# Picked rows by products with the node table as weights, and two tiles turned per transposition, in a two-layer graph network kernel

## The chip, the cores and the metric

One core of a Trainium2 chip runs the kernel. The metric is the device time of one execution in microseconds. The kernel before took 3176.13 us (median of three runs, 3175.92 to 3198.59).

## What is computed

A graph of 6250 nodes with 64 features each and 200000 edges, sorted by their destination, goes through two networks. The first has three layers that gather by a log of sums of exponentials over the incoming edges. The second is the one that the change touches: one message per edge, made by a small perceptron from the row of the edge's source node and 17 edge attributes, summed per destination node, and an update of the nodes.

```python
msg_input = jnp.concatenate([node_feats[src], edge_sh, edge_radial], axis=-1)   # 64 + 9 + 8 columns
h = jax.nn.silu(msg_input @ W1 + b1)
h = jax.nn.silu(h @ W2 + b2)
messages = h @ W3 + b3
aggregated = jax.ops.segment_sum(messages, dst, num_segments=node_feats.shape[0])
update_input = jnp.concatenate([node_feats, aggregated], axis=-1)
gate = jax.nn.sigmoid(update_input @ G + gb)
u = jax.nn.silu(_layernorm(update_input @ U1 + ub1, ln1_g, ln1_b))
return node_feats + gate * _layernorm(u @ U2 + ub2, ln2_g, ln2_b)
```

## The kernel before

The first network runs up to about 1195 us of the profiled execution and is not touched. Its result, the node table `m_tab`, lies in HBM. Then comes the message stage, up to about 3057 us, and the end stage with the update of the nodes.

The message stage goes through 391 slots of 512 edges (`BE`; four tiles of 128 edges, `TB`). Slots are counted in laps of 15 (`LOOP`): lap 0 is written out, laps 1 to 25 are a loop on every engine, and the last lap has one slot, of three tiles. A slot takes these steps; a slot's number within its lap is k.

- **Rows.** POOL gathers the 512 source rows from `m_tab` into `m_rows` by four indirect transfers (`gather_rows`, line 663), edges on partitions. A slot's buffer is free when the slot 15 before it has been turned.
- **Turn.** PE transposes the four tiles of 128 x 64 into one bank of PSUM (`turn_rows`, line 950, semaphore `turn_done`), and ACT copies the 64 x 512 result into `m_msg` (`keep_turned`, line 1320, `turn_kept`). The 17 attributes of the edges are loaded by SP into the rows below it.
- **Products.** PE multiplies by W1 (`hidden_in`, line 972), ACT takes the first SiLU (line 1326), PE multiplies by W2 (`hidden_out`, line 979), ACT takes the second SiLU in place in PSUM (line 1331).
- **Sum.** DVE runs a masked scan over the 512 edges (`scan_slot`, line 2114), which adds up the messages of one destination. PE multiplies the scan by W3 (`rows_back`, line 987, eight instructions), ACT copies the rows out (`rows_out`, line 1338), SP stores them.

PE's order in iteration k is: turn of slot k, W1 of slot k-1, W2 of slot k-2, W3 of slot k-4. ACT's is: keep of slot k, first SiLU of k-1, second SiLU of k-2, rows out of k-4. So a slot's steps are spread over several iterations, and each engine has a slot's time to answer the other.

One slot of each lap in laps 1 to 25, k = 14 (`PICKED`), is not gathered by POOL. Its rows are picked on PE: DVE marks, for each of 49 blocks of 128 nodes, which edge has which node as its source (`mark_pick`, a table of ones and zeros in bf16, node on the partition, edge along the row), and PE multiplies these marks by the node table. The table was split beforehand into three bf16 parts of 64 columns whose sum is the fp32 value (`node_parts`, 49 x 3 x 64). The 49 blocks are taken in nine groups (`PICKS`: eight of six blocks, one of one block), in iterations k = 5 to 13, right behind the turn (`pick_rows`, line 960). In the kernel before, a tile's marks are the weights and the three parts (192 columns) move, so that each tile's rows come out with the edge on the partition and the three parts side by side. DVE adds the three parts into `m_rows` (`join_parts`, line 2101, ahead of the scan of slot 11), and at k = 14 PE turns these rows like gathered ones.

```python
PICKED = LOOP - 1
PICKS = [(a, min(6, J - a)) for a in range(0, J, 6)]
PICK_RING, PICK_BLOCKS, PICK_LAG = 3, 6, 5
```

After the last store, POOL gathers the sums of the nodes by 49 indirect transfers that add (line 678), and the end stage follows them.

Of the kernel before, what the change touches and what calls it, by code (L numbers as in the profile page):

```python
# [11 lines left out]
ALU = mybir.AluOpType  # L12
ACT = mybir.ActivationFunctionType
AX = mybir.AxisListType

P = 128
N_NODES, D, HID = 6250, 64, 128
# [5 lines left out]
TB = 4  # L23
# [89 lines left out]
def build(nc, x_in, dst_in, prev_in, first_in, src_in, src_row, rows_in, attr_in, w_in, v_in, out):  # L113
    with ExitStack() as ctx:
# [139 lines left out]
        back = [ps[:, SLOTS + k, :] for k in range(SLOTS)]  # L254
        m_turn, m_in = ps[0:D, 0, :], ps[:, 1, :]
        m_term = [ps[:, 2 + k, :] for k in range(TERM_RING)]
        m_pick = [ps[:, 3 + TERM_RING + n, 0:2 * PARTS * D].rearrange("p (t q d) -> p t q d", t=2, q=PARTS) for n in range(2)]
        m_back = [ps[:, 2 + TERM_RING, k * TB * D:(k + 1) * TB * D] for k in range(BACK_RING)]
# [428 lines left out]
        def _(pe):  # L687
# [252 lines left out]
            def turn_rows(s, k, lap, tiles_of=TB):  # L940

                if k == PICKED and not isinstance(lap, int):
                    pe.wait_ge(picked, lap)
                else:
                    pe.wait_ge(e1.gathered[k], DMA * (TB * lap + tiles_of))
                if not isinstance(lap, int) or s >= 1:
                    pe.wait_ge(e1.turn_kept, s)
                pe.sem_inc(alone, 1)
                for t in range(TB):
                    last = pe.transpose(m_turn[:, t * P:(t + 1) * P], m_rows[:, k, t, :], ident[:, :])  # L950
                last.then_inc(e1.turn_done, 1)

            def pick_rows(lap, n):

                pe.wait_ge(pick_ready, len(PICKS) * (lap - 1) + n + 2)
                pe.sem_inc(alone, 1)
                first, blocks = PICKS[n]
                for a in range(first, first + blocks):
                    for t in range(TB):
                        last = pe.matmul(ps[:, 3 + TERM_RING + t // 2, (t % 2) * PARTS * D:(t % 2 + 1) * PARTS * D],  # L960
                                         pick[:, n % PICK_RING, (a - first) * PICK_COLS + t * P:(a - first) * PICK_COLS + (t + 1) * P],
                                         node_parts[:, a, :, :].rearrange("p q d -> p (q d)"),
                                         start=a == 0, stop=a == J - 1, skip_group_check=True)
                last.then_inc(pick_used, 1)

# [34 lines left out]
            with pe.Fori(1, LAPS - 1) as i:  # L1000
                for k in range(LOOP):
                    s = LOOP * i + k
                    turn_rows(s, k, i)
                    if PICK_LAG <= k < PICK_LAG + len(PICKS):
# [80 lines left out]
        def _(act):  # L1085
# [231 lines left out]
            def keep_turned(s, k):  # L1317

                act.wait_ge(e1.turn_done, s + 1 + ROW_RING)
                act.activation(m_msg[0:D, k % ATTR_RING, :], m_turn, ACT.Copy).then_inc(e1.turn_kept, 1)  # L1320

# [27 lines left out]
            with act.Fori(1, LAPS - 1) as i:  # L1349
                for k in range(LOOP):  # L1350
                    s = LOOP * i + k
                    keep_turned(s, k)
                    first_silu(s - 1, (k - 1) % LOOP, True)
# [73 lines left out]
        def _(dve):  # L1427
# [669 lines left out]
            def join_parts(lap):  # L2097

                dve.wait_ge(pick_used, PICK_RING + len(PICKS) * lap)
                for n in range(2):  # L2100
                    last = dve.tensor_reduce(m_rows[:, PICKED, 2 * n:2 * n + 2, :], m_pick[n].rearrange("p t q d -> p t d q"), AX.X, ALU.add)
                last.then_inc(picked, 1)

# [24 lines left out]
            with dve.Fori(1, LAPS - 1) as i:  # L2128
                for k in range(LOOP):
                    if k == 0:  # L2130
                        know_pick(i)
                    if k == PICK_LAG + len(PICKS) - 3:
                        join_parts(i)
# [146 lines left out]
```

## Time and profile before

| What | Value |
|---|---|
| median of three runs | 3176.13 us |
| the profiled execution | 3190.82 us, its span 3189.1 us |
| PE busy | 2775.3 us, 87% of the span |
| PE weight loads busy | 2221.7 us, 70% |
| DVE busy | 1921.6 us, 60% |
| ACT busy | 1573.9 us, 49% |
| POOL busy | 1517.2 us, 48% (of the stretch from 1300 to 3000 us: 1285.7 us) |
| instructions of picks on PE | 4900, 452.4 us busy |
| transpositions of rows on PE | 1564, 248.8 us busy |
| indirect gathers of rows on POOL | 1463, 1392.6 us busy |

Busy times are shares of a span with several stages that have different limits; what a change in one stage does is read from that stage. The time between two of POOL's gathers is shown as idle with the releaser "issue", which is time in which the engine waited for nothing that the profile shows. Durations of matmuls are modelled from issue to the end of the pipeline, so what a group of them costs PE is read from the distance of their starts.

### The profile page before, as it was taken

The page shows a single profiled execution, that of the slowest core. Times are in us where ns is not written, and L with a number is a line of the kernel's source. Part 1 is how long each engine was busy: PE and PEld are TensorE (multiplying, and loading weights), DVE is VectorE, ACT ScalarE, POOL GpSimd, SP SyncE. Part 2 cuts the span into 40 slices and gives each one's busy share as a digit, 9 for nine tenths or more (in the row PEclk, how much of TensorE's full clock was granted, in tenths as well). Part 3 has the DMA queues.
Part 4 walks back from the last instruction along what each step waited for, and adds up shares of the span by engine and source line. Part 5 has one row for each costly group of instructions (what it writes and reads, how often), then busy time and mean ns, then how long its engine had stood idle before and what let it go on. Part 6 is the DMA issues. An engine that isn't in the chain of part 4 may idle for free.

```text
span 3189.1 us, 64692 instructions
## 1 busy us (share of the span) xinstructions
PE 2775.3 (87%) x21543; PEld 2221.7 (70%) x21543; DVE 1921.6 (60%) x2346; ACT 1573.9 (49%) x2603; POOL 1517.2 (48%) x1572
## 2 busy tenths in 40 slices
PE   4499999948999985899899999998999999999965
PEld 3377777748998973666677766666776766667654
DVE  5899999973444554455655555555555555555526
ACT  2488888833332223455444545544544554444434
POOL 4000000000000007777777777777777777777765
PEclk9999999979999986999999999999999999999976
DMA  3133333327988973445444445554445555445421
GB/s 109 61 141 161 141 161 141 161 121 294 369 326 350 356 263 84 110 123 127 124 115 123 121 120 125 126 121 115 123 121 119 120 129 122 120 118 124 121 48 30
DMA packets 216658, 477.08 MB, mean 150 GB/s; under 512 B 53932, under 2 KB 114910, under 8 KB 197601
## 3 DMA queue, kind: packets, MB, share of 16 engines
q1 hardware_dynamic: 159976, 422.33, 38.3%
q0 software_dynamic: 55632, 52.47, 10.5%
q10 hardware_dynamic: 1001, 1.66, 0.1%
q8 instruction: 28, 0.46, 0.1%
q14 instruction: 21, 0.17, 0.0%
HBM read 339.87 MB, written 136.41 MB: 149 GB/s over the span
## 4 chain that ended last, share of the span: by engine, by line
PE 39%; POOL 31%; issue 13%; DVE 11%; DMA 3%; ACT 1%; DVEq 1%; POOLq 0%; ACTq 0%
POOL arena L663 29%; PE ps L791 14%; PE ps L810 6%; PE ps L960 5%; PE ps L972 3%; PE ps L979 3%; PE ps L987 3%; DMA arena<-m_tab,m_idx 3%; DVE arena L1864 2%; POOL ybuf L678 2%; PE ps L950 2%; DVE stageT L1840 2%; PE ps L706 1%; PE ps L694 0%; POOL arena L604 0%
## 5 line engine op out<-in xcount | busy, mean ns | idle before, releaser
L663 POOL DMA_INDIRECT arena<-m_tab,m_idx x1463 | 1392.6, 952 | 1578.3 <-issue 1564.6
L2114 DVE TENSOR_TENSOR_SCAN arena<-arena,ps 128x512 f32<-128x512 f32 x391 | 500.4, 1280 | 852.5 <-ACT ps L1331 706.7
L987 PEld LDWEIGHTS ps<-weights,arena 128*128 128x128 f32 x3128 | 424.8, 197 | 203.5 <-issue 200.0
L1326 ACT ACTIVATE arena<-ps,weights 128x512 f32<-128x512 f32 x391 | 268.8, 688 | 556.9 <-PE ps L972 556.8
L791 PE MATMUL ps<-arena 128*128 128x195 bf16 (+1 forms) x4802 | 481.5, 248 | 32.5 <-DVE arena L1806 31.9
L791 PEld LDWEIGHTS ps<-arena 128*128 128x128 f16 x4802 | 416.9, 98 | 63.0 <-DVE arena L1806 32.1
L960 PE MATMUL ps<-ends,arena 128*128 128x192 bf16 x4900 | 452.4, 250 | 0.0
L972 PE MATMUL ps<-arena,weights 81*128 81x512 f32 x782 | 435.9, 641 | 0.0
L979 PE MATMUL ps<-arena,weights 128*128 128x512 f32 x782 | 425.6, 627 | 0.0
L960 PEld LDWEIGHTS ps<-ends,arena 128*128 128x128 bf16 x4900 | 420.8, 99 | 4.2
L987 PE MATMUL ps<-weights,arena 128*128 128x64 f32 x3128 | 403.2, 273 | 1.7 <-ACT arena L1338 1.7
L1193 ACT ACTIVATE arena<-ps 128x588 f16<-128x588 f32 (+1 forms) x539 | 346.6, 644 | 107.2 <-PE ps L810 97.7
L950 PE MATMUL ps<-ident,arena 128*64 128x128 f32 x1564 | 248.8, 284 | 172.8 <-DMA arena<-m_tab,m_idx 172.0
L2095 DVE TENSOR_SCALAR arena<-stage,node_no 128x3096 bf16<-128x3096 int16 (+1 forms) x225 | 368.9, 1640 | 0.0
L1864 DVE TENSOR_TENSOR arena<-arena 128x2352 bf16<-128x2352 f16 (+1 forms) x294 | 351.4, 1224 | 16.6 <-PE ps L810 16.6
L1320 ACT ACTIVATE arena<-ps 64x512 f32<-64x512 f32 x391 | 231.3, 592 | 215.4 <-PE ps L950 202.9
L950 PEld LDWEIGHTS ps<-ident,arena 128*64 128x64 f32 x1564 | 171.4, 126 | 190.3 <-issue 187.4
L1331 ACT ACTIVATE ps<-ps,weights 128x512 f32<-128x512 f32 x391 | 258.8, 662 | 87.9 <-PE ps L979 83.3
L979 PEld LDWEIGHTS ps<-arena,weights 128*128 128x128 f32 x782 | 158.5, 203 | 205.4 <-issue 204.6
L810 PE MATMUL ps<-arena 128*128 128x294 bf16 x1078 | 192.3, 297 | 34.3 <-DVE arena L1864 31.3
L791 PE MATMUL ps<-wide,arena 128*128 128x192 bf16 x2401 | 204.7, 247 | 6.6 <-DMA arena<-count_d 3.8
L791 PEld LDWEIGHTS ps<-wide,arena 128*128 128x128 f16 x2401 | 200.7, 99 | 7.4 <-issue 3.9
(269 smaller groups left out, 2265.1 us busy)
## 6 DMA issues: line engine op xcount, KB each, us to landing
arena<-count_d SPq DMA_DIRECT2D x98, 1568.0 KB, 8.4
arena<-keep_d SPq DMA_DIRECT2D x391, 256.0 KB, 4.0
count_d<-arena SPq DMA_DIRECT2D x49, 1568.0 KB, 5.1
scan_rows<-arena SPq DMA_DIRECT2D x391, 128.0 KB
arena<-m_tab,m_idx POOLq DMA_INDIRECT x1463, 3.4
arena<-attr_in SPq DMA_DIRECT2D x391, 34.0 KB
arena<-src_row SPq DMA_DIRECT2D x25, 258.0 KB
hT_d<-stageT ACTq DMA_DIRECT2D x12, 132.0 KB
```

The source lines that it names most:

```text
L663: pool.indirect_dma_start(m_rows[:, k, t, :], None, m_tab, bass.IndirectOffsetOnAxis(ap=m_idx[:, k, t:t + 1].bitcast(U32), axis=0))\
L791: last = pe.matmul(ps[:, bank, 0:rhs.shape[2]], blocks[block][:, a, :], rhs[:, a, :], start=(a == 0), stop=(a == J - 1), skip_group_check= ...
L810: last = pe.matmul(ps[:, bank, 0:WCOLS], hot_b[b][:, k % BATCH, :, i], hot_a[:, slot, k % UNIT, :, i], start=(i == 0), stop=(i == WT - 1))
L950: last = pe.transpose(m_turn[:, t * P:(t + 1) * P], m_rows[:, k, t, :], ident[:, :])
L960: last = pe.matmul(ps[:, 3 + TERM_RING + t // 2, (t % 2) * PARTS * D:(t % 2 + 1) * PARTS * D], pick[:, n % PICK_RING, (a - first) * PICK_C ...
L972: pe.matmul(m_in, W("W1"), m_msg[:, k % ATTR_RING, :], start=True, stop=True).then_inc(e1.in_done, 1)
L979: pe.matmul(m_term[k % TERM_RING], W("W2"), m_hid[:, k % HID_RING, :], start=True, stop=True).then_inc(e1.w2_done, 1)
L987: last = pe.matmul(m_back[k % BACK_RING][:, t * D:(t + 1) * D], m_scan[:, k % SCAN_RING, t * P:(t + 1) * P], W("W3"), start=True, stop=True)
L1193: act.activation(blocks[r][:, :, 2 * m * WD:2 * m * WD + 2 * wd].rearrange("p a (w d) -> p a w d", w=2), ps[:, two:two + 2, 0:wd * J].rear ...
L1864: dve.tensor_tensor(hot_a[:, u % HOT_SLOTS, 0:n, :, :], iota_w[:, :, :].unsqueeze(1).to_broadcast([P, n, WCOLS, WT]), keys, ALU.is_equal). ...
L2095: dve.tensor_scalar(of, src, node_no[:, first:first + 1], None, ALU.is_equal).then_inc(pick_ready, 1)
L2114: dve.tensor_tensor_scan(m_scan[:, k % SCAN_RING, :], m_mask[:, k % MASK_RING, :], m_term[k % TERM_RING], before, ALU.mult, ALU.add).then_ ...
```

## The change

Which operand of the picks moves is swapped. The node table's parts are now the weights, and all 512 edges of the slot's marks move in one instruction: for each block one product with two parts (128 weight columns, result `pick_upper`: part 0 on partitions 0 to 63, part 1 on 64 to 127) and one with the third part (64 weight columns, `pick_low`). The result comes with the features on the partitions, which is the turned form, so the picked slot is not turned. ACT copies `pick_low` into `m_msg` (`keep_low`), and DVE adds the two others in place (`join_parts`, two steps, now ahead of the scan of slot 12). The first of the last two products counts as the picked slot's turn, and the second addition as its keep.

The gathered slots are turned by two transpositions of 128 x 128, two tiles side by side, in place of four of 128 x 64. The second tile of a pair then lies on partitions 64 to 127, so that ACT keeps a slot by two copies of 64 x 256 in place of one of 64 x 512.

```diff
-        m_turn, m_in = ps[0:D, 0, :], ps[:, 1, :]
+        m_turn, m_in = ps[:, 0, 0:BE // 2], ps[:, 1, :]
+        pick_upper, pick_low = ps[:, 3 + TERM_RING, :], ps[0:D, 4 + TERM_RING, :]
@@ turn_rows
-                if k == PICKED and not isinstance(lap, int):
-                    pe.wait_ge(picked, lap)
-                else:
-                    pe.wait_ge(e1.gathered[k], DMA * (TB * lap + tiles_of))
+                pe.wait_ge(e1.gathered[k], DMA * (TB * lap + tiles_of))
-                for t in range(TB):
-                    last = pe.transpose(m_turn[:, t * P:(t + 1) * P], m_rows[:, k, t, :], ident[:, :])
+                for t in range(0, TB, 2):
+                    last = pe.transpose(m_turn[:, t // 2 * P:(t // 2 + 1) * P],
+                                        m_rows[:, k, t:t + 2, :].rearrange("p t f -> p (t f)"), ident[:, :])
@@ pick_rows
-                    for t in range(TB):
-                        last = pe.matmul(ps[:, 3 + TERM_RING + t // 2, (t % 2) * PARTS * D:(t % 2 + 1) * PARTS * D],
-                                         pick[:, n % PICK_RING, (a - first) * PICK_COLS + t * P:(a - first) * PICK_COLS + (t + 1) * P],
-                                         node_parts[:, a, :, :].rearrange("p q d -> p (q d)"),
+                    of = pick[:, n % PICK_RING, (a - first) * PICK_COLS:(a - first) * PICK_COLS + BE]
+                    upper = pe.matmul(pick_upper, node_parts[:, a, 0:2, :].rearrange("p q d -> p (q d)"), of,
+                                      start=a == 0, stop=a == J - 1, skip_group_check=True)
+                    low = pe.matmul(pick_low, node_parts[:, a, 2, :], of, start=a == 0, stop=a == J - 1, skip_group_check=True)
+                if n == len(PICKS) - 1:
+                    upper.then_inc(e1.turn_done, 1)
@@ PE loop
-                    turn_rows(s, k, i)
+                    if k != PICKED:
+                        turn_rows(s, k, i)
@@ keep_turned, keep_low
-                act.activation(m_msg[0:D, k % ATTR_RING, :], m_turn, ACT.Copy).then_inc(e1.turn_kept, 1)
+                to = m_msg[0:D, k % ATTR_RING, :].rearrange("p (q t e) -> p q t e", t=2, e=P)
+                for t in range(2):
+                    last = act.activation(to[:, :, t, :], m_turn[t * D:(t + 1) * D, :].rearrange("p (q e) -> p q e", e=P), ACT.Copy)
+                last.then_inc(e1.turn_kept, 1)
+            def keep_low(lap):
+                act.wait_ge(pick_used, PICK_RING + len(PICKS) * lap)
+                act.wait_ge(e1.in_done, LOOP * lap + PICKED - ATTR_RING + 1)
+                act.activation(m_msg[0:D, PICKED % ATTR_RING, :], pick_low, ACT.Copy).then_inc(picked, 1)
@@ join_parts
-                dve.wait_ge(pick_used, PICK_RING + len(PICKS) * lap)
-                for n in range(2):
-                    last = dve.tensor_reduce(m_rows[:, PICKED, 2 * n:2 * n + 2, :], m_pick[n].rearrange("p t q d -> p t d q"), AX.X, ALU.add)
-                last.then_inc(picked, 1)
+                dve.wait_ge(picked, 2 * lap - 1)
+                of = m_msg[0:D, PICKED % ATTR_RING, :]
+                dve.tensor_tensor(of, of, pick_upper[D:2 * D, :], ALU.add).then_inc(picked, 1)
+                dve.wait_ge(picked, 2 * lap)
+                dve.tensor_tensor(of, of, pick_upper[0:D, :], ALU.add).then_inc(e1.turn_kept, 1)
@@ DVE loop
-                    if k == PICK_LAG + len(PICKS) - 3:
+                    if k == PICKED - 2:
                         join_parts(i)
```

The change moves instructions at two places. The first is PE's end of a lap, the iterations k = 13 and 14 of the loop. Of before (950 is the turn, 960 the picks, 972, 979 and 987 the products with W1, W2 and W3):

```order
L950 MATMUL ps<-ident,arena 64x128 x4
L955 REGISTER_ALU
L960 MATMUL ps<-ends,arena 128x192 x4
L972 MATMUL ps<-arena,weights 128x512
L979 MATMUL ps<-arena,weights 128x512
L987 MATMUL ps<-weights,arena 128x64 x4
L947 REGISTER_ALU
L950 MATMUL ps<-ident,arena 64x128 x4
L972 MATMUL ps<-arena,weights 128x512
L979 MATMUL ps<-arena,weights 128x512
L987 MATMUL ps<-weights,arena 128x64 x4
```

The same place of the change (947 is the turn, 958 and 960 the picks, 971, 978 and 986 the products):

```order
L947 MATMUL ps<-ident,arena 128x128 x2
L953 REGISTER_ALU
L958 MATMUL ps<-arena,ends 128x512
L960 MATMUL ps<-arena,ends 64x512
L971 MATMUL ps<-arena,weights 128x512
L978 MATMUL ps<-arena,weights 128x512
L986 MATMUL ps<-weights,arena 128x64 x4
L968 REGISTER_ALU
L971 MATMUL ps<-arena,weights 128x512
L978 MATMUL ps<-arena,weights 128x512
L986 MATMUL ps<-weights,arena 128x64 x4
```

The turn of k = 14 is gone, a turn has two instructions for four, and a block of picks has two of 512 columns for four of 192. In k = 5 to 12 there stand six such pairs (12 instructions) where 24 stood.

The second place is DVE's order in the iterations k = 11 and 12, where the parts are joined. Of before (2114 is a scan, 2101 the join, 2062 the copy of the next indices):

```order
L2099 ISA
L2101 TENSOR_REDUCE arena<-ps 128x128 [waits pick_used]
L2101 TENSOR_REDUCE arena<-ps 128x128
L2106 REGISTER_ALU [waits m_mask_loaded1]
L2114 SCALAR_TENSOR_TENSOR arena<-arena,ps 128x512 [waits m_scan_done,m_back_done,m_silu2_done]
L2061 REGISTER_ALU
```

Of the change (2127 is a scan, 2113 and 2115 the join, 2074 the copy of the next indices):

```order
L2119 REGISTER_ALU [waits m_mask_loaded1]
L2127 SCALAR_TENSOR_TENSOR arena<-arena,ps 128x512 [waits m_scan_done,m_back_done,m_silu2_done]
L2111 ISA
L2113 TENSOR_TENSOR arena<-arena,ps 64x512 [waits picked]
L2115 TENSOR_TENSOR arena<-arena,ps 64x512 [waits picked]
L2073 REGISTER_ALU
```

The join has moved behind the scan of slot 11, and it waits for ACT's copy (`picked`) where it waited for PE's last pick (`pick_used`).

## Rows read from the trace of the kernel before

**Rows 1.** The page: the span, and the chain that ended last, by engine.
```profile
span 3189.1 us, 64692 instructions
...
PE 39%; POOL 31%; issue 13%; DVE 11%; DMA 3%; ACT 1%; DVEq 1%; POOLq 0%; ACTq 0%
```
**Rows 2.** Stretches, gathers (line 663) alone: length, POOL busy (count), clock, DMA.
```profile
1300.00:1670.00 370.00, 279.99 (x296) 0.94 0.49 121
...
2410.00:2780.00 370.00, 279.74 (x296) 0.95 0.51 123
...
3037.00:3058.00 21.00, 0.43 (x1) 0.87 0.33 91
```
**Rows 3.** Waits, 1300 to 3000 us: us in total, times, longest.
```profile
PE ps L950 <- DMA arena<-m_tab,m_idx: 134.9, 76, 3.9
...
POOL arena L663 <- PE ps L950: 10.1, 33, 0.3
```
**Rows 4.** Groups of instructions, 1300 to 3000 us: count, busy, mean ns, idle before.
```profile
L663 POOL DMA_INDIRECT arena<-m_tab,m_idx x1359 | 1285.7, 946 | 414.5 <-issue 401.1 <-PE ps L950 10.1 <-DVE m_idx L2062 3.4
L2114 DVE TENSOR_TENSOR_SCAN arena<-arena,ps 128x512 f32<-128x512 f32 x363 | 464.5, 1280 | 761.4 <-ACT ps L1331 621.4 <-PE ps L987 133.5 <-DVE stage L2081 6.4
...
L1326 ACT ACTIVATE arena<-ps,weights 128x512 f32<-128x512 f32 x363 | 249.6, 687 | 526.6 <-PE ps L972 526.6
L1331 ACT ACTIVATE ps<-ps,weights 128x512 f32<-128x512 f32 x363 | 240.3, 662 | 77.0 <-PE ps L979 72.5
...
L1320 ACT ACTIVATE arena<-ps 64x512 f32<-64x512 f32 x364 | 215.3, 591 | 172.2 <-PE ps L950 160.3 <-issue 0.2
...
L1338 ACT ACTIVATE arena<-ps 128x256 f32<-128x256 f32 x363 | 139.5, 384 | 79.7 <-PE ps L987 77.9 <-issue 1.9
```
**Rows 5.** PE in order of time, lap 24, k = 12 to 14 and on: start, length.
```profile
2961.91 0.60 PE L950 MATMUL ps<-ident,arena 128*64 128x128 f32 x4
2962.35 2.14 PE L960 MATMUL ps<-ends,arena 128*128 128x192 bf16 x24
2964.33 1.05 PE L972 MATMUL ps<-arena,weights 81*128 81x512 f32 x2
...
2966.07 1.00 PE L987 MATMUL ps<-weights,arena 128*128 128x64 f32 x8
2966.91 0.60 PE L950 MATMUL ps<-ident,arena 128*64 128x128 f32 x4
...
2970.26 0.60 PE L950 MATMUL ps<-ident,arena 128*64 128x128 f32 x4
...
2976.92 0.60 PE L950 MATMUL ps<-ident,arena 128*64 128x128 f32 x4 [0.50 <-DMA arena<-m_tab,m_idx]
```
**Rows 6.** The chain that ended last, end of the message stage: start, length.
```profile
2996.61 0.60 PE ps L950 x4
...
3046.24 0.91 PE ps L972 x2
...
3058.58 1.58 POOL ybuf L678
```
**Rows 7.** POOL in order of time, lap 0, one gather.
```profile
1244.06 4.02 POOL L663 DMA_INDIRECT arena<-m_tab,m_idx  x1 [0.30 <-PE ps L950]
```
**Rows 8.** DVE in order of time, at that gather.
```profile
1243.85 3.40 DVE L2074 TENSOR_TENSOR ybuf<-hbuf,ends 128x3136 f32<-128x3136 f32 x1
```
**Rows 9.** DVE in order of time, end stage, two additions with an operand in PSUM.
```profile
3097.64 0.56 DVE L2159 TENSOR_TENSOR ybuf<-ps,rowvec 128x384 f32<-128x384 f32 x1 [6.64 <-PE ps L1067]
...
3121.63 1.36 DVE L2149 TENSOR_TENSOR arena<-ps,rowvec 128x1152 f32<-128x1152 f32 x1 [0.68 <-PE ps L1048]
```
**Rows 10.** POOL in order of time, the gather that began under the second.
```profile
3122.67 1.54 POOL L678 DMA_INDIRECT ybuf<-scan_rows,end_idx  x1 [0.30 <-issue]
```
**Rows 11.** The chain, end stage: six transpositions with 64 and with 128 weight columns.
```profile
3139.17 1.46 PE ps L1036 x6
...
3157.87 1.53 PE ps L1058 x6
```

More of the change, by code:

```diff
@@ L254, in build @@
         back = [ps[:, SLOTS + k, :] for k in range(SLOTS)]
-        m_turn, m_in = ps[0:D, 0, :], ps[:, 1, :]
+        m_turn, m_in = ps[:, 0, 0:BE // 2], ps[:, 1, :]
         m_term = [ps[:, 2 + k, :] for k in range(TERM_RING)]
-        m_pick = [ps[:, 3 + TERM_RING + n, 0:2 * PARTS * D].rearrange("p (t q d) -> p t q d", t=2, q=PARTS) for n in range(2)]
+        pick_upper, pick_low = ps[:, 3 + TERM_RING, :], ps[0:D, 4 + TERM_RING, :]
         m_back = [ps[:, 2 + TERM_RING, k * TB * D:(k + 1) * TB * D] for k in range(BACK_RING)]
@@ L958, in pick_rows @@
                 for a in range(first, first + blocks):
-                    for t in range(TB):
-                        last = pe.matmul(ps[:, 3 + TERM_RING + t // 2, (t % 2) * PARTS * D:(t % 2 + 1) * PARTS * D],
-                                         pick[:, n % PICK_RING, (a - first) * PICK_COLS + t * P:(a - first) * PICK_COLS + (t + 1) * P],
-                                         node_parts[:, a, :, :].rearrange("p q d -> p (q d)"),
-                                         start=a == 0, stop=a == J - 1, skip_group_check=True)
-                last.then_inc(pick_used, 1)
+                    of = pick[:, n % PICK_RING, (a - first) * PICK_COLS:(a - first) * PICK_COLS + BE]
[4 more added lines that the diff above has]
+                    upper.then_inc(e1.turn_done, 1)
+                low.then_inc(pick_used, 1)
             def hidden_in(s, k, lap):
@@ L1351, in _ @@
                     s = LOOP * i + k
-                    keep_turned(s, k)
+                    if k == PICKED:
+                        keep_low(i)
+                    else:
+                        keep_turned(s, k)
                     first_silu(s - 1, (k - 1) % LOOP, True)
```

## The prediction, made before the change was run

> **What bounds the kernel now.** I start with the page. The chain that ended last gives PE 39%, POOL 31% and "issue" 13% [rows 1], which looks like a kernel that PE bounds and that a cheaper turn would speed up. That reading mixes two engines that run side by side in the message stage, so I look at the stage itself.
>
> There I take POOL's gathers by stretches: 296 in 370 us near the start of the stage and 296 in 370 us near its end [rows 2], which is 1.250 us for each, to the third digit. The groups and the waits say why. A gather takes 946 ns, and the idle time before one is 414.5 us over 1359 gathers, 0.305 us each, nearly all of it put down to POOL's own issue [rows 4]; what is put down to PE has the same 0.3 us at the longest (33 times, 10.1 us) [rows 3]. So POOL never pauses, and a lap of 14 gathered slots lasts 14 x 4 x 1.25 = 70.0 us whatever the others do, as long as they keep up. PE in turn waits for gathers: 76 times, 134.9 us [rows 3]. The stage is bound by POOL, whose work the change leaves as it is.
>
> How much room has PE? In a slot with picks the starts are 5.00 us apart, from 2961.91 to 2966.91: turn 0.44, picks 1.98, W1 and W2 1.74 together, W3 0.84 [rows 5]. That happens to be a slot's time on POOL, 4 x 1.25. Iteration k = 13, with one block, takes 2970.26 - 2966.91 = 3.35 [rows 5]. A slot without picks takes 0.44 + 2.58 = 3.02. A lap is 8 x 5.00 + 3.35 + 6 x 3.02 = 61.5 us of work in 70.0 us, so 8.5 us are free. They lie in k = 1 to 4, where PE has caught up and waits for each gather, as at 2976.92 [rows 5].
>
> One place is not bound by POOL: the very end. The last gather begins in the stretch at 3037 [rows 2], and PE still has slots to do. The chain runs on PE without a gap from the first pick slot of lap 25, 2996.61, to W1 of the last slot at 3046.24, 49.6 us, and then over the last products and stores to POOL's closing transfers at 3058.58 [rows 6]. What the change does to PE's pace in lap 25 moves the end; what it does in laps 1 to 24 goes into the 8.5 us.
>
> **The change, part by part.**
>
> *Picks.* 24 instructions of 192 columns take 1.98 us, 82.5 ns each, 0.43 ns for a column [rows 5]: they cost what their columns cost. Twelve of 512 columns come to 12 x 512 x 0.43 = 2.64 us, 0.66 more. No row shows a bf16 product of 512 columns. The nearest rows bound it: below, by 82.5 ns for an instruction whatever its width (0.99 us); above, by the 0.43 us of one fp32 instruction of 512 columns (W1 and W2: four in 1.74) [rows 5], 5.16 us. I take the price by columns, since that row has the type, the place and the clock of these picks, and fp32 is another type.
>
> The Trainium skill ("TensorE: Matmul & The Clock Gate", "Back-to-back issue gap") gives about 131 ns a product as the sustained rate at 512 columns, beside 216 ns for an isolated one; by the first the twelve would take 1.57 us, by the row 2.64. The 0.43 ns a column of the row is the second figure's pace, and no run here shows 131 ns.
>
> *Turn.* Four transpositions take 0.44 us, 0.11 each [rows 5]. Two remain, with 128 weight columns for 64. Six with 64 took 1.46 us in the end stage, six with 128 took 1.53 [rows 11], so 5% more: 2 x 0.11 x 1.05 = 0.23 us, 0.21 less a slot. Bounds: 0.22, and 0.44 if the wider load is not hidden. The picked slot loses its turn, 0.44.
>
> *New pace.* A pick slot: 0.23 + 2.64 + 2.58 = 5.45 us, 0.45 over POOL's 5.00. Over k = 5 to 12 PE falls 3.6 us behind. Iteration 13 takes 0.23 + 0.44 + 2.58 = 3.25, iteration 14 2.58, the others 2.81.
>
> *Keep.* ACT's one copy takes 591 ns, one of 256 columns 384 [rows 4]; two are 0.77, 0.18 more a slot. ACT's four steps of a slot go from 0.59 + 0.69 + 0.66 + 0.38 = 2.3 us [rows 4] to 2.5, in at least 2.8. The next turn and the W1 that need it come about a slot later, so it costs nothing; without that cover it would cost 0.18 a slot, and only in lap 25.
>
> *Join.* An addition with an operand in PSUM took 0.56 us at 384 columns and 1.36 at 1152 [rows 9], so about 0.69 at 512. Two follow ACT's copy of 0.59. After the last pick PE has two iterations of products, 5.2 us, until the turn of the next slot 0 asks for the join. Within them: W3 of iteration 13 ends at 2.6, rows out 0.38, copy 0.59, additions 1.38, and four hand-overs of about 0.2 (ACT's rows out waits 77.9 us in 363 times [rows 4]): 5.75. PE stalls some 0.5 us. Queued behind the join on DVE are the scan of slot 12, the indices of slots 10 to 14 of the next lap, which POOL needs most of a lap later, and the scan of 13; the scan of 12 needs a second SiLU that ACT does after its copy, 0.69 + 0.66 us later [rows 4], as long as the two additions take. Bounds: no stall, or 1.4 us if the additions lie wholly outside.
>
> *A lap.* 8 x 5.45 + 3.25 + 2.58 + 0.5 + 5 x 2.81 = 64.0 us of 70.0. PE still keeps up: in laps 1 to 24 nothing changes. POOL's ring is 15 slots long, so 3.6 us of lag don't reach it.
>
> *The end.* From the first pick slot of lap 25 to W1 of the last slot: + 8 x 0.45 - 0.10 (k = 13) - 0.44 (k = 14) + 0.5 (stall) - 0.21 (last turn) = +3.35 us. Lap 0 follows POOL as before.
>
> **The sum.** Against the profiled execution, 3190.8 + 3.4 = 3194.2. That execution lies 14.7 us above the median of the runs shown, so on the median it is 3176.1 + 3.4 = 3179.5.
>
> **The rivals.**
>
> *The additions hold up POOL.* In lap 0 a gather took 4.02 us and not 0.95; it began 0.2 us after an addition of 3.40 us with both operands in SBUF and ended with it [rows 7, 8]. If the new additions did so, each would hit the moment of a gather's start with 0.69 of 1.25 and hold it 0.35 on average: 0.19 us, 50 in all, +9.6: 3189. At worst, all of each, +34.5: 3214. Against: one operand is in PSUM, as with the scans, and beside 363 scans the gathers average 946 ns [rows 4]; in the end stage a gather began under an addition from PSUM and took the 1.54 us of its neighbours [rows 9, 10].
>
> The Trainium skill ("SBUF — State Buffer", "Who interferes with whom") has a DVE instruction with at most one SBUF input leave POOL alone, outside two-port modes, which would make this +0. The scans agree. The page also infers that an addition of two SBUF operands does not stall descriptors; the 4.02 us speak against that.
>
> *PE becomes the bound.* This is the one that ends clearly slower. A lap has 98 picks and 6.0 us free, so it begins at 0.22 + 0.061 = 0.28 us a pick, and 1% is lost at 0.29. At the upper bound of 0.43 us a lap lasts 64.0 + 98 x 0.21 = 84.6, 14.6 more, 25 times: 3540. For it: the busy means of these products are 0.25 us, above their spacing. Against: the spacing is 82.5 ns at 192 columns without a gap.
>
> *The picks are cheaper than by columns.* With 0.0825 us a pick, a slot takes 0.23 + 0.99 + 2.58 = 3.8 us, less than 5.00, and PE waits for each gather in lap 25 too. The end then comes after 40.0 + 3.0 + 3.1 + 2.8 = 48.9 us of the 49.6 before: -0.7, 3175. More cannot be gained, since the last gather lands when it did. By the skill's 131 ns ("TensorE: Matmul & The Clock Gate", "Back-to-back issue gap") a slot would be under 5.00 as well, and the end the same. A gain over 1%, 32 us, would need a faster POOL, for which I see nothing.
>
> **How the numbers follow.** Forecast 0.77, additions that hold POOL 0.07, PE as the bound 0.04, cheaper picks 0.10, something that I don't see that speeds it up 0.02. The time is that of the forecast, 3179.5. The range takes the case of cheaper picks below and, above, the dearer turn (10 slots x 0.21 = 2.1), the longer stall (0.9), the mean case of held gathers, and the spread of the runs shown (up to 22 us over the median): 3173 to 3203. About 1% is what a measurement here can tell from no change. Faster by more 0.02; slower by more 0.05 (PE as the bound, and a little of the held gathers); within 1% 0.93.
>
> **What would show it.** Right: gathers still 296 in 370 us with a mean of 946 ns; pick slots with 12 products in 2.6 us and about 5.4 us in all, a lap still 70.0 us; a turn of 0.23; PE's waits for gathers about 2.5 us a lap shorter; 53 us in place of 49.6 from the first pick slot of lap 25 to the last W1. Wrong: POOL waiting for PE by more than 0.3 us, gathers stretched beside the additions, or a lap over 70.0 us.

## The result, and the profile after

The change made the kernel slower: 3338.9 us (median of ten runs) against 3176.1 for the kernel before in the same session, a ratio of 1.049 with a 95% interval of 1.046 to 1.052. The forecast was 3179.5 us in a range of 3173 to 3203, so the time lies 136 us above its upper end.

The page of the changed kernel: its span, the busy times of the engines, and the chain that ended last, by engine.

```profile
span 3343.0 us, 58494 instructions
...
PE 3044.0 (91%) x18261; PEld 1936.9 (58%) x18261; DVE 1925.9 (58%) x2346; ACT 1596.1 (48%) x2969; POOL 1516.9 (45%) x1572
...
PE 66%; DVE 15%; issue 6%; POOL 5%; DMA 4%; ACT 2%; SPq 1%; DVEq 1%; ACTq 0%; POOLq 0%
```

PE has 39% of the chain before and 66% now, POOL 31% and now 5% [rows 1]. That there are 6198 fewer instructions in all says nothing of the time. The stretches of gathers, as in [rows 2], show when it turned:

```profile
1300.00:1670.00 370.00, 279.75 (x296) 0.99 0.45 111
1670.00:2040.00 370.00, 263.89 (x280) 1.00 0.44 113
...
2780.00:3150.00 370.00, 253.55 (x269) 1.00 0.43 112
```

In the first 370 us POOL still does its 296 gathers; its ring of 15 slots lets it run ahead of PE. Then the ring is full, and POOL does only what PE lets it do. The waits from 1300 to 3150 us, as in [rows 3]:

```profile
POOL arena L663 <- PE ps L947: 113.1, 42, 5.8
...
PE ps L947 <- DMA arena<-m_tab,m_idx: 4.1, 1, 4.1
```

The two have changed places. PE waited 76 times for gathers and now once; POOL waited for PE 33 times for 0.3 us at the longest, and now up to 5.8 us. PE is the bound. The gathers themselves, the picks, the copies of the turn, the picks' weight loads and the join, as in [rows 4] for the same stretch (1300 to 3150 us):

```profile
L663 POOL DMA_INDIRECT arena<-m_tab,m_idx x1389 | 1313.9, 946 | 531.0 <-issue 407.6 <-PE ps L947 113.1 <-DVE m_idx L2074 10.3
L960 PE MATMUL ps<-arena,ends 128*64 128x512 bf16 x1188 | 478.9, 403 | 0.0
L958 PE MATMUL ps<-arena,ends 128*128 128x512 bf16 x1188 | 460.6, 388 | 9.9 <-DVE arena L2107 9.9
L1322 ACT ACTIVATE arena<-ps 64x256 f32<-64x256 f32 x682 | 254.8, 374 | 10.2 <-PE ps L947 4.1
...
L960 PEld LDWEIGHTS ps<-arena,ends 128*64 128x64 bf16 x1188 | 126.1, 106 | 287.0 <-issue 287.0
L958 PEld LDWEIGHTS ps<-arena,ends 128*128 128x128 bf16 x1188 | 114.1, 96 | 235.4 <-issue 235.4
...
L2113 DVE TENSOR_TENSOR arena<-arena,ps 64x512 f32<-64x512 f32 x24 | 16.6, 690 | 0.8
L2115 DVE TENSOR_TENSOR arena<-arena,ps 64x512 f32<-64x512 f32 x24 | 16.3, 678 | 0.8
```

A gather still takes 946 ns, so the additions don't hold it. Where PE's time went is seen in one slot with picks, its products (PE) and weight loads (PEld) in order of time: start, length, and behind the loads the idle time of the load unit.

```profile
2914.78 0.39 PE L947 MATMUL ps<-ident,arena 128*128 128x128 f32 x2
2915.01 0.38 PE L958 MATMUL ps<-arena,ends 128*128 128x512 bf16 x1
2915.32 0.40 PE L960 MATMUL ps<-arena,ends 128*64 128x512 bf16 x1
2915.66 0.39 PE L958 MATMUL ps<-arena,ends 128*128 128x512 bf16 x1
...
2918.93 1.13 PE L971 MATMUL ps<-arena,weights 81*128 81x512 f32 x2
2919.89 1.02 PE L978 MATMUL ps<-arena,weights 128*128 128x512 f32 x2
...
2921.59 0.39 PE L947 MATMUL ps<-ident,arena 128*128 128x128 f32 x2
2921.82 0.38 PE L958 MATMUL ps<-arena,ends 128*128 128x512 bf16 x1
```
```profile
2915.32 0.11 PEld L960 LDWEIGHTS ps<-arena,ends 128*64 128x64 bf16 x1 [0.32 <-issue]
2915.65 0.10 PEld L958 LDWEIGHTS ps<-arena,ends 128*128 128x128 bf16 x1 [0.23 <-issue]
```

Twelve products take 2918.93 - 2915.01 = 3.92 us, 0.327 each, where 0.22 was forecast. The loads tell why: each starts together with its own product (2915.32 and 2915.32), not during the product before it, and the load unit stands idle for 0.23 us until then. What a product costs is then its 512 columns, 0.216 us as the runs below show, and about 0.11 us of load that nothing hides. The slot takes 2921.59 - 2914.78 = 6.81 us where 5.45 was forecast. From the first product of lap 1 to that of lap 25 there are

```profile
1316.41 0.38 PE L958 MATMUL ps<-arena,ends 128*128 128x512 bf16 x1
...
3136.69 0.38 PE L958 MATMUL ps<-arena,ends 128*128 128x512 bf16 x1 [0.48 <-DVE arena L2107]
```

(3136.69 - 1316.41) / 24 = 75.85 us a lap, where POOL needs 70.0.

One thing on how the runs below are compared. This stage does not begin at the same moment in all executions: the first gather starts at 1184, 1199 or 1207 us, in kernels whose code before it is the same, and the times of the kernel before run from 3170 to 3199 us, which fits. So beside each ratio I give the time from the first gather to the end of the span, which leaves that out: 3189.1 - 1199.0 = 1990.1 us for the kernel before, 3343.0 - 1199.1 = 2143.9 for the changed one. This is one execution of each kernel, and it is not exact either: in the seven of these kernels that have laps of 15 slots and gathers at the full rate, the 1463 gathers take from 1832.5 to 1838.3 us from the first to the last, 1837.5 in the kernel before. A difference of a few us therefore says nothing by itself.

### The profile page after: what moved, and what is told of

It is laid out like the page before. It is cut to its first block, busy times and chain, and to the rows that moved or that the text cites. A ratio compares the mean times of both kernels' runs of the same rounds, so it can differ in the third digit from the quotient of the medians.

```text
span 3343.0 us, 58494 instructions
## 1 busy us (share of the span) xinstructions
PE 3044.0 (91%) x18261; PEld 1936.9 (58%) x18261; DVE 1925.9 (58%) x2346; ACT 1596.1 (48%) x2969; POOL 1516.9 (45%) x1572
## 4 chain that ended last, share of the span: by engine, by line
PE 66%; DVE 15%; issue 6%; POOL 5%; DMA 4%; ACT 2%; SPq 1%; DVEq 1%; ACTq 0%; POOLq 0%
PE ps L791 13%; PE ps L960 12%; PE ps L958 11%; PE ps L971 8%; PE ps L978 6%; PE ps L810 6%; PE ps L986 5%; DMA arena<-src_row 3%; DVE stage L2093 3%; POOL arena L663 2%; DVE arena L1876 2%; POOL ybuf L678 2%; PE ps L947 2%; DVE stageT L1852 1%; DVE arena L2107 1%
## 5 line engine op out<-in xcount | busy, mean ns | idle before, releaser
L986 PEld LDWEIGHTS ps<-weights,arena 128*128 128x128 f32 x3128 | 414.0, 193 | 199.0 <-issue 162.8
L960 PE MATMUL ps<-arena,ends 128*64 128x512 bf16 x1225 | 493.8, 403 | 0.0
L958 PE MATMUL ps<-arena,ends 128*128 128x512 bf16 x1225 | 474.9, 388 | 9.9 <-DVE arena L2107 9.9
L978 PE MATMUL ps<-arena,weights 128*128 128x512 f32 x782 | 408.6, 604 | 0.0
L960 PEld LDWEIGHTS ps<-arena,ends 128*64 128x64 bf16 x1225 | 130.0, 106 | 296.0 <-issue 296.0
L1322 ACT ACTIVATE arena<-ps 64x256 f32<-64x256 f32 x732 | 273.6, 374 | 52.3 <-PE ps L947 45.8
L978 PEld LDWEIGHTS ps<-arena,weights 128*128 128x128 f32 x782 | 151.8, 194 | 192.9 <-issue 192.2
L958 PEld LDWEIGHTS ps<-arena,ends 128*128 128x128 bf16 x1225 | 117.7, 96 | 242.2 <-issue 242.2
```

The costliest lines, as they stand in the source:

```text
L958: upper = pe.matmul(pick_upper, node_parts[:, a, 0:2, :].rearrange("p q d -> p (q d)"), of, start=a == 0, stop=a == J - 1, skip_group_chec ...
L960: low = pe.matmul(pick_low, node_parts[:, a, 2, :], of, start=a == 0, stop=a == J - 1, skip_group_check=True)
L978: pe.matmul(m_term[k % TERM_RING], W("W2"), m_hid[:, k % HID_RING, :], start=True, stop=True).then_inc(e1.w2_done, 1)
L986: last = pe.matmul(m_back[k % BACK_RING][:, t * D:(t + 1) * D], m_scan[:, k % SCAN_RING, t * P:(t + 1) * P], W("W3"), start=True, stop=True)
```

## Experiments

Three theories for the 0.11 us: the *width* of the weights changes with each product, 128 columns and 64 in turn, and a load of another width does not go ahead of the running product; or 512 moving columns of bf16 keep the next load back; or the marks as moving operand do, whatever the form.

**1. The same width for all.** The second product takes the third part together with the second once more, 128 weight columns, and ACT copies rows 64 to 127 of its result, the third part.

```diff
-low = pe.matmul(pick_low, node_parts[:, a, 2, :], of, ...)
+low = pe.matmul(pick_low, node_parts[:, a, 1:3, :].rearrange("p q d -> p (q d)"), of, ...)
```

> The third part's product with 128 weight columns (parts 1 and 2; part 1 is computed twice and its copy is not used), the rest as in the change. In the change each pick product is 0.327 us behind the one before, and the next weight load does not start behind a running product, as it does everywhere else. Theory W (the 64-column bf16 load, in turn with a 128-column one, keeps loads from going ahead): now both have one form, a pair of products takes 0.44 us where it took 0.655, a pick slot 5.4 us, a lap 70.0 us, 3180 us in all. Theory N (a bf16 product with 512 moving columns keeps the next load back): nothing changes, pair 0.655, lap 75.6 us, 3335 us. Theory M (marks as the moving operand cost that, whatever the form): as N.

Measured: 3194.8 us, ratio 1.003 (0.999 to 1.006). Products and loads of a slot:

```profile
2605.09 0.38 PE L958 MATMUL ps<-arena,ends 128*128 128x512 bf16 x1
2605.30 0.38 PE L960 MATMUL ps<-arena,ends 128*128 128x512 bf16 x1
```
```profile
2599.72 0.10 PEld L960 LDWEIGHTS ps<-arena,ends 128*128 128x128 bf16 x1
2599.93 0.10 PEld L958 LDWEIGHTS ps<-arena,ends 128*128 128x128 bf16 x1
```

More weight columns, and the products are 0.216 us apart; the loads come without idle time ahead and lie under the product before. Gathers are back at 297 in 370 us. From the first gather to the end it takes 3200.2 - 1207.0 = 1993.2 us, 3.1 more than before, where the prediction has +3.4 for picks at 0.22 us. The end itself shows it: from the first pick slot of lap 25 to W1 of the last slot there are 3057.33 - 3004.90 = 52.43 us, against 3046.07 - 2996.61 = 49.46 in the kernel before.

**2. The same products in another order:** first the six with 128 columns, then the six with 64.

```diff
+for a in range(first, first + blocks):      # a loop of its own for the second product
+    of = pick[...]
     low = pe.matmul(pick_low, node_parts[:, a, 2, :], of, ...)
```

> In each group of picks the six products with 128 weight columns come first, then the six with 64. Theory W, if it is the turn-about of the two forms: 0.22 us each for nearly all, pick slot 5.5 us, lap 70.0 us, 3180 us; if it is the 64-column load itself: 0.22 and 0.33 us, pick slot 6.1 us, lap about 70.5 us, 3190 us. Theories N and M: nothing changes, 0.327 us each, 3335 us.

Measured: 3186.7 us, ratio 1.002 (0.999 to 1.006); 1990.7 us from the first gather, 0.6 over before.

```profile
2599.74 0.38 PE L958 MATMUL ps<-arena,ends 128*128 128x512 bf16 x1
2600.05 1.48 PE L962 MATMUL ps<-arena,ends 128*64 128x512 bf16 x6
2601.47 1.13 PE L973 MATMUL ps<-arena,weights 81*128 81x512 f32 x2
```

Six products with 64 columns take 1.42 us with one change of width at the end, 0.31 stands at the change from 128 to 64. Counts, columns and widths are those of the changed kernel; the order of the widths alone makes nearly all of its loss. That only 0.6 us remain is in part luck: the gathers of this execution took 1832.5 us, 5.0 less than before, and from the last gather to the end there are 158.2 us against 152.6.

**3. Half the moving columns:** the widths still in turn, but 256 columns a product and twice as many.

```diff
-    upper = pe.matmul(pick_upper, ..., of, ...)
-    low = pe.matmul(pick_low, ..., of, ...)
+    for h in range(2):                       # columns 256 h to 256 h + 255
+        upper = pe.matmul(pick_upper[:, half], ..., of[:, half], ...)
+        low = pe.matmul(pick_low[:, half], ..., of[:, half], ...)
```

> Each pick product moves 256 columns, twice as many products, same weights (128 and 64 columns in turn). Theory N: products of 256 columns let the next load go ahead, 0.109 us each, 0.44 us a block, pick slot 5.4 us, lap 70.0 us, 3180 us. Theories W and M: each product still pays a load of 0.11 us, 0.87 us a block, pick slot 8.1 us, lap 86 us, about 3600 us.

Measured: 3611.6 us, ratio 1.136 (1.130 to 1.143).

```profile
2580.41 0.30 PE L962 MATMUL ps<-arena,ends 128*64 128x256 bf16 x1
2580.64 0.28 PE L960 MATMUL ps<-arena,ends 128*128 128x256 bf16 x1
```

0.22 us each, with half the columns: 0.107 of columns and the same 0.11. The 512 columns are not the cause.

**4. The turn alone:** the kernel before with two-tile transpositions and two copies by ACT, its picks untouched.

```diff
-for t in range(TB):                          # four transpositions, one copy
+for t in range(0, TB, 2):                    # two transpositions of 128 weight columns, two copies
```

> The kernel before with the turn of the change alone (two tiles a transposition, two copies on ACT); the picks as before. All theories: a turn of 0.23 us for 0.44, pick slot 4.8 us, POOL still the bound at 1.250 us a gather, lap 70.0 us; the end about 10 x 0.21 = 2 us earlier at most. 3174 us, ratio 0.999 to 1.000.

Measured: 3192.8 us, ratio 1.002 (1.000 to 1.005), and 1989.8 us from the first gather, 0.3 less than before. PE waits for gathers 174.8 us in 85 times, in place of 134.9 in 76 [rows 3]: the saving turned into waiting, as POOL binds.

**5. Half the changes of width:** two products with 128 columns, then two with 64.

```diff
+for b in range(first, first + blocks, 2):    # upper of two blocks, then low of the same two
```

> Blocks are taken two at a time: two products with 128 weight columns, then two with 64, so half the changes of width are gone; products, columns and sums are the changed kernel's. Theory W (a bf16 load of another width than the weights in use does not go ahead, about 0.11 us each): 6 of 12 products of a slot lose 0.11 us, picks 3.92 - 0.66 = 3.26 us, slot 6.81 - 0.66 = 6.15, lap 75.6 - 8 x 0.66 = 70.4 us, next to POOL's 70.0: 3180 to 3200 us. The starts should read 0.22, 0.33, 0.22, 0.33. A theory in which it is the number of column groups in use or the third part as such that costs: 3339 us, as the changed kernel.

Measured: 3217.0 us, ratio 1.014 (1.011 to 1.017).

```profile
2606.28 0.59 PE L960 MATMUL ps<-arena,ends 128*128 128x512 bf16 x2
2606.80 0.62 PE L964 MATMUL ps<-arena,ends 128*64 128x512 bf16 x2
2607.35 0.61 PE L960 MATMUL ps<-arena,ends 128*128 128x512 bf16 x2
```

From one pair with 64 columns to the next with 128 there are 0.55 us, from 128 to 64 0.52: two products in 0.54 us, 0.22 + 0.32, as theory W had it; the slot takes 6.13. The time is 17 us over the range given there, and how it got there is worth a look: gathers still run at 297 in 370 us, but from the first gather to the end it is 3213.1 - 1198.9 = 2014.2 us, 24 more than before. PE's picks come round every 70.74 us from lap 1 to lap 25, 0.74 over POOL's 70.0 and about 18 us in 24 laps; the ring of 15 slots keeps this from POOL. In lap 25 the eight slots at 6.13 us for 5.00 add 9. Behind the last gather, at 3032.9, PE is left with all of it: 180.2 us to the end against 152.6, 27.6 more. Gathers that were done 3.6 us sooner in this execution bring that to 24.

**6. The old turn with the new picks.**

```diff
-for t in range(0, TB, 2):
+for t in range(TB):                          # and one copy by ACT
```

> The changed picks and join with the old turn of four transpositions and one copy by ACT. With PE as the bound each slot's turn counts in full: 14 x 0.21 = 3.0 us more a lap, 78.6 us for 75.6, 25 times, so 3339 + 75 = 3414 us. If the turn's second half lies beside something else even then: 3339 us.

Measured: 3401.5 us, ratio 1.072 (1.069 to 1.076). Slots are 7.02 us, 0.21 longer than the changed kernel's 6.81, so in a slot with picks the turn is worth what was forecast. The sum is less: from the first gather to the end it takes 3400.1 - 1207.1 = 2193.0 us, 49 more than the changed kernel and not 75, and a lap 77.86 us, 2.0 more than 75.85 and not 3.0. The changed kernel waits for marks and scans where this one doesn't (9.4 us against 0.5 from 1500 to 3000 us, 0.4 a lap), and the iteration k = 0, behind the join, is as long in both (3.02 and 3.01 us). That is some 0.6 of the missing 1.0 us; the rest was not traced.

**7. 96 columns in turn with 64.**

```diff
-upper = pe.matmul(pick_upper, node_parts[:, a, 0:2, :].rearrange("p q d -> p (q d)"), of, ...)
+upper = pe.matmul(pick_upper[0:96, :], node_parts[:, a, :, :].rearrange("p q d -> p (q d)")[:, 0:96], of, ...)
```

> Tells a change of width from the 128-column load as such: the first product of each block has 96 weight columns for 128, in turn with 64 as before, and both additions read the first 64 rows, so the sums of the picked rows are wrong and the time alone is looked at. If any change between widths keeps the load back: pairs stay at 0.65 us, lap 75 us, about 3335 us (the load of 96 columns may be a little shorter). If it is the 128-column load beside a narrower one: pairs at 0.436 us, lap 64 us of PE, POOL bounds, 3176 to 3200 us.

Measured: 3357.1 us, ratio 1.058 (1.053 to 1.064).

```profile
2644.15 0.40 PE L960 MATMUL ps<-arena,ends 128*64 128x512 bf16 x1
2644.48 0.42 PE L958 MATMUL ps<-arena,ends 128*96 128x512 bf16 x1
2644.83 0.40 PE L960 MATMUL ps<-arena,ends 128*64 128x512 bf16 x1
```

Pairs of 0.68 us, so it is not the load of 128 columns that is special: 96 and 64 in turn cost as much. But not every change of width does. The first product of a slot stands behind the turn, which has 128 weight columns here:

```profile
2643.73 0.12 PEld L958 LDWEIGHTS ps<-arena,ends 128*96 128x96 bf16 x1
2644.15 0.11 PEld L960 LDWEIGHTS ps<-arena,ends 128*64 128x64 bf16 x1 [0.29 <-issue]
```

Its load of 96 columns starts at 2643.73, without idle time ahead, 0.11 us before its product (2643.84); the next load, of 64, waits.

**8. Only 64 columns:** each of the three parts by itself, 18 products a slot, the second into rows 64 to 127 of PSUM as in the changed kernel.

```diff
+for q, to in enumerate((pick_upper[0:D, :], pick_upper[D:2 * D, :], pick_low)):
+    low = pe.matmul(to, node_parts[:, a, q, :], of, ...)
```

> Every part has a product of its own with 64 weight columns, 18 to a slot for 12: no width changes among the picks, half as many products again. Theory W: 18 x 0.216 = 3.89 us and two changes at the borders of the slot, as long as the changed kernel's 3.92; slot about 6.9, lap about 76 us, 3340 to 3360 us. If instead each product pays the 0.11 us whatever its neighbours: 18 x 0.327 = 5.9 us, slot 8.8, lap 91.5 us, about 3735 us.

Measured: 3197.7 us, ratio 1.008 (1.005 to 1.011); from the first gather 3196.6 - 1207.2 = 1989.4 us, 0.7 under before. A miss, on the good side:

```profile
2603.92 2.78 PE L959 MATMUL ps<-arena,ends 128*64 128x512 bf16 x18
2606.63 1.13 PE L972 MATMUL ps<-arena,weights 81*128 81x512 f32 x2
```

18 products take 2.71 us to the next W1, with 0.1 for its change of width: 2.6, which is 12 x 0.216. Either such a product costs 0.144 us, or the first two of each block, whose outputs are different halves of the PSUM rows, run side by side. The loads add to run 7:

```profile
2603.92 2.30 PEld L959 LDWEIGHTS ps<-arena,ends 128*64 128x64 bf16 x18 [0.17 <-issue]
```

At the very place where 96 columns went ahead, behind the turn's 128, the first load of 64 waits for its own product (2603.92). So every load of the picks that waited in these runs, and W1's behind them, has a bf16 product of 64 columns on one side and a wider one on the other. Products of 96 and 128 columns in turn were not run.

**9. and 10. One half or two.** All products add up in one bank: in one run all in rows 0 to 63, in the other in turn in rows 0 to 63 and 64 to 127, with one addition behind them.

```diff
+j = PARTS * a + q
+low = pe.matmul(pick_half[0], node_parts[:, a, q, :], of, ...)        # run 9
+low = pe.matmul(pick_half[j % 2], node_parts[:, a, q, :], of, ...)    # run 10
```

> Tells why three products with 64 weight columns took the time of two where the second wrote the other half of the PSUM rows. Here all 18 of a slot add up into rows 0 to 63 of one bank, in place of two banks and a join (the join's additions fall away with it). If products run side by side only when they go to different halves: 18 x 0.216 = 3.89 us, slot 0.23 + 3.89 + 0.2 + 2.58 = 6.9, lap 8 x 6.9 + 3.4 + 2.6 + 5 x 2.8 = 75.2 us and perhaps 1 us of waits, 25 times 5 to 6 us over 70: 3320 to 3350 us, gathers down to about 275 in 370 us. If a product with 64 weight columns simply costs 0.144 us: 2.6 us, slot 5.7, POOL bounds with 296 gathers in 370 us, 3172 to 3200 us.

> The same single bank, but the 18 products of a slot go in turn to rows 0 to 63 and rows 64 to 127, and one addition joins the two halves. If two products run side by side whenever they go to different halves: 9 steps of 0.216 = 1.94 us, slot 0.23 + 1.94 + 0.2 + 2.58 = 4.95, lap 8 x 4.95 + 3.1 + 2.6 + 5 x 2.8 = 59.3 us of POOL's 70.0. Even so no gain: POOL bounds, 296 gathers in 370 us, from the first gather to the end 1989 to 1990 us as before (1990.1), so 3172 to 3200 us, ratio 0.997 to 1.006. If every third product stands alone, as where the third part had its own bank: 2.62 us, slot 5.7, the same time.

Measured: run 9 3361.7 us, ratio 1.056 (1.048 to 1.064), 12 over the range given; run 10 3192.4 us, ratio 1.001 (0.998 to 1.004). The slots, of run 9 and then of run 10:

```profile
2642.92 4.07 PE L960 MATMUL ps<-arena,ends 128*64 128x512 bf16 x18
2646.92 1.13 PE L973 MATMUL ps<-arena,weights 81*128 81x512 f32 x2
```
```profile
2645.91 0.41 PE L947 MATMUL ps<-ident,arena 128*128 128x128 f32 x2 [2.58 <-DMA arena<-m_tab,m_idx]
2646.25 3.82 PE L960 MATMUL ps<-arena,ends 128*64 128x512 bf16 x18
...
2652.66 0.39 PE L947 MATMUL ps<-ident,arena 128*128 128x128 f32 x2
2652.98 2.13 PE L960 MATMUL ps<-arena,ends 128*64 128x512 bf16 x18
...
2657.70 0.39 PE L947 MATMUL ps<-ident,arena 128*128 128x128 f32 x2
```

The same 18 products take 4.00 us in one half; in two halves a slot falls to 2657.70 - 2652.66 = 5.04 us, which leaves them about 2.1, nine steps of 0.216 and the change at the border. So products of 64 columns run two at a time where their outputs are different halves. The first slot shown of run 10 is slower: PE had waited 2.58 us before it, and the stretch

```profile
2645.91:2650.00 4.09, 4.09 (x21) 0.58 0.12 28
```

was granted 0.58 of the clock, mostly the lower level of 1.2 GHz; from 2653 to 2658 us it is 1.00, the level of 2.4 GHz. From the first gather to the end, run 10 takes 3185.3 - 1199.0 = 1986.3 us, 3.8 under before: the cheapest picks of all, and no gain beyond what executions differ by, since POOL still binds with 296 gathers in 370 us.

**11. and 12. Fewer gathers.** If POOL binds, a gain must come from it: laps of 12 slots, with one picked in each, and seven groups of seven blocks; run 11 with the picks of run 10, run 12 with those of the kernel before.

```diff
-LOOP = 15
+LOOP = 12
-PICKS = [(a, min(6, J - a)) for a in range(0, J, 6)]
-PICK_RING, PICK_BLOCKS, PICK_LAG = 3, 6, 5
+PICKS = [(a, min(7, J - a)) for a in range(0, J, 7)]
+PICK_RING, PICK_BLOCKS, PICK_LAG = 3, 6, 4   # the seventh block is marked by an instruction of its own
```

> The two-halves version with laps of 12 slots for 15: one slot in 12 is picked, in place of one in 15, seven groups of seven blocks a lap, and the rings that must divide the lap become 4 or 6 deep. If POOL's gathers are the bound and PE's room is all that the change can give: 1439 gathers for 1463, 24 x 1.25 = 30 us less; lap 44 x 1.25 = 55.0 us; PE needs 7 x (0.23 + 11 x 0.216 + 0.2 + 2.58) + 4 x 2.81 + 2.58 = 51.5 of it. From the first gather to the end 1956 us (1986.4 with 15), time 3142 to 3170, ratio 0.986 to 0.995. If the shorter lead of the picks (4 slots for 5) makes PE wait for the marks, or the larger share of picks makes PE the bound: lap over 55.5 us and no gain.

> The kernel before, its picks and turn untouched, with the same laps of 12 slots: tells whether a gain of the other run needs the cheaper picks at all. PE needs 7 x (0.44 + 28 x 0.0825 + 2.58) + 4 x 3.02 + 2.58 = 52.0 of POOL's 55.0 us a lap, so POOL binds here too: the same 30 us, from the first gather to the end 1960 us (1990.1 with 15), ratio 0.986 to 0.995. If PE or the join binds: lap over 55.5 us, ratio 0.995 or more.

Measured: 3224.9 us, ratio 1.013 (1.008 to 1.018), and 3194.2 us, ratio 1.003 (1.000 to 1.006). No gain. The waits of run 11 from 1300 to 3000 us:

```profile
PE ps L960 <- DVE arena L2107: 105.6, 28, 4.6
...
POOL arena L663 <- DVE m_idx L2076: 78.7, 59, 3.6
...
POOL arena L663 <- PE ps L947: 4.3, 14, 0.3
```

About once a lap PE waits for DVE's marks, 105.6 / 28 = 3.8 us, more than the 3.5 us that it had to spare, and gathers fall to 284 in 370 us, which is 57.3 us for the 44 of a lap in place of 55.0. So the rival named there came in, a wait for the marks and a lap over 55.5 us. But POOL itself does not wait for PE's turns (4.3 us, never over 0.3). It waits 78.7 us for DVE's copy of the next indices (`m_idx`), which has its place among the scans and marks in DVE's order; the scans in turn wait for ACT and PE. Run 12 shows both waits too, 75.5 us in 27 times for marks and 42.4 in 44 for indices, and its gathers fall from 296 to 286 in 370 us. Whether the marks, the indices or the scans are late first, and whether it is the lead of four slots for five or DVE's two instructions for a mark, was not tried apart, nor a version that makes the marks or the copy earlier; no version here is measurably faster than the kernel before.

## Why the prediction was wrong

**The step that failed** is the price of the picks: "they cost what their columns cost. Twelve of 512 columns come to 12 x 512 x 0.43 = 2.64 us". They took 3.92. The price by columns itself holds: 512 columns take 0.216 us in runs 1 and 2. What was left out is that in [rows 5] each of the 24 products had its weight load hidden, all being of one width, and that the change gives PE two widths in turn. The loads of before, from 1300 to 3000 us, show it:

```profile
L960 PEld LDWEIGHTS ps<-ends,arena 128*128 128x128 bf16 x4728 | 406.4, 99 | 4.1
```

Ahead of 4728 loads there are 4.1 us of idle time in all, ahead of the changed kernel's 1188 loads of 64 columns 287.0. The prediction asked for the turn whether its wider load is hidden (0.44 us if not) and did not ask it for the picks, where nothing stands for the load in the sum. Each of 98 products then pays 0.107 us of load, 10.5 us a lap, and only 6.0 were free.

**The rival that came in** was named: PE as the bound, beginning at 0.28 us a pick; it got 0.327. Its own sum gives a lap of 64.0 + 98 x 0.107 = 74.5 us, the trace 75.85. Of the other 1.35 us some 0.5 are waits for marks (9.4 us in these 24 laps) and scans (2.0). The rest is the change back to W1's weights, which the sum has not: W1 behind picks takes 2919.89 - 2918.93 = 0.96 us, in run 1 0.86, and that nine times a lap. But it had 0.04, because I asked only whether the *columns* could cost 0.43 us, as fp32 does, and held the even spacing of 82.5 ns against it, which is a row of loads of one width. The busy means of the old products, held for it, were the wrong place to look; the order of the new ones, 128, 64, 128, 64, stood in the diff.

The Trainium skill has a rule that bears on it: by "TensorEngine Tiling (Array Packing)", "Key Properties", a change of the tiling mode, and not of the tile alone, drains TensorE, and its "Available Configurations" have 64 of 128 columns as a mode with two tiles. The runs agree, and give the price: 0.11 us for each change between 128 and 64, 0.12 between 96 and 64, none from the turn's 128 to 96, and none among products of one width in either half. I had not weighed that rule; the one that I did weigh (the Trainium skill, "TensorE: Matmul & The Clock Gate", "Back-to-back issue gap"), 131 ns a product at 512 columns, is not what the runs show: 216 ns back to back with one width in run 1.

**The other terms, one by one.** The turn: 0.23 forecast, 2921.82 - 2921.59 = 0.23. ACT's copies: 0.77 for two, 2 x 374 ns. The stall at the join: 0.5 forecast, about 0.3 in the trace. The additions: 0.69 each, measured 0.69 and 0.68, and gathers stayed at 946 ns, so the rival of held gathers is out; this agrees with the Trainium skill ("SBUF — State Buffer", "Who interferes with whom") on an instruction with one SBUF input. (The gather held in lap 0 did not end with the addition, as the prediction reads [rows 7, 8], but 0.83 us behind it, 1248.08 against 1247.25, which is about what a gather takes.) The bound before: right, since the saved half of a turn (run 4) and picks at 2.1 us (run 10) gain nothing measurable. The end: +3.4 us forecast, +3.0 in run 1 (52.43 us for 49.46), which has the forecast's prices; in the changed kernel the end is dearer too, as its slots are.

**Where the time went.** 2143.9 - 1990.1 = 153.8 us from the first gather. 24 laps of 75.85 in place of 70.0 are 140; the rest, 14, is the end, where the eight slots of lap 25 with six blocks take 1.8 us longer each (6.81 for 5.00) on a path that was PE's even before.

## What to carry to other kernels

The cost of a product is its columns only while the next weights load under it, so look at the order of weight *shapes* on PE and not only at counts and columns: products of one width in a row cost 0.216 us here, the same products with 128 and 64 columns in turn 0.327. Putting all of one width ahead of the other took the loss away. And where another engine binds, first work out how much a cheaper step could bring (3.8 us, 0.1%, in run 10) and how little a dearer one may cost before the bound moves (0.06 us a product).

## What the runs showed of the hardware that was not expected

- Between bf16 products of 64 weight columns and wider ones a weight load starts only with its own product: 128 and 64 columns in turn (pairs of 0.655 us), 96 and 64 (0.68), 128 and 64 with half the moving columns (0.44); with one width two products of 512 columns take 0.432. From the turn's 128 columns to 96 the load goes ahead (run 7), to 64 it does not (run 8). By the Trainium skill ("TensorEngine Tiling (Array Packing)", "Key Properties") a change of mode drains the engine, which fits; why the fp32 transpositions with 64 weight columns in [rows 5], next to loads of 128, show no such loss (four in 0.44 us) stays open.
- Products with 64 weight columns whose outputs are different halves of the PSUM rows run side by side: 18 in about 2.1 us, against 4.0 where all go to one half. The Trainium skill ("TensorEngine Tiling (Array Packing)", "Key Properties") has tiles work on their own, and this agrees.
- A ring can hide a new bound: with PE 0.74 us a lap over POOL (run 5) the gathers kept their rate through 2780 us, and the loss, 27.6 us behind the last gather, came at the end.
